# Moving the load of the constants behind the V, U and LoRA weights in a transformer layer

**Trace summary.** The page is one execution under the profiler, slowest core; times in us unless marked ns, Lnnn a source line. Parts: engine busy times, 40 slices in busy tenths (PEclk is TensorE's granted clock), DMA queues, the critical chain, the costliest instruction groups (busy, mean ns, idle before and its releaser), DMA issues.

```text
span 1087.7 us, 14323 instructions; the slowest of 8 cores (1058.1 to 1087.7 us)
## 1 busy us (share of the span) xinstructions
PE 791.7 (73%) x4402; PEld 383.2 (35%) x4402; DVE 324.1 (30%) x783; ACT 443.8 (41%) x740; POOL 36.9 (3%) x47
## 2 busy tenths in 40 slices
PE   0257778198889548888918888964888967777776
PEld 0023333044444224444404444422444423222222
DVE  1125532521221442221251222144222133333333
ACT  1112311177773047777107777413777711111111
POOL 2200032000000000000000000000000000000000
PEclk9999989555557855555955555695555578777778
DMA  4865444400000500000150000025000452222222
GB/s 99 146 100 133 118 82 88 71 2 1 1 2 11 92 15 2 1 1 2 27 89 1 2 1 1 2 48 97 11 2 1 79 126 87 78 77 78 77 78 97
DMA packets 57865, 55.02 MB, mean 51 GB/s; under 512 B 37967, under 2 KB 46175, under 8 KB 57727
## 3 DMA queue, kind: packets, MB, share of 16 engines
q10 hardware_dynamic: 9728, 33.56, 10.4%
q0 software_dynamic: 14272, 12.16, 7.9%
q1 hardware_dynamic: 33792, 8.39, 4.3%
HBM read 39.96 MB, written 8.39 MB: 44 GB/s over the span
## 4 chain that ended last, share of the span: by engine, by line
PE 58%; DMA 14%; DVE 13%; issue 8%; ACT 5%; POOL 1%; ACTq 1%; DVEq 1%; POOLq 0%; SPq 0%
PE psB L589 24%; PE psA L613 14%; PE psB L731 8%; PE psA L518 6%; DMA aS<-aS 5%; DMA aQK<-x 3%; ACT numb L604 3%; PE psB L518 3%; DVE tg_b L687 3%; DMA wg_bf<-w_gT 2%; DVE aS L749 2%; DVE vaug L752 2%; DMA aS<-w_qk 2%; ACT aS L745 2%; DVE aS L549 1%
## 5 line engine op out<-in xcount | busy, mean ns | idle before, releaser
L589 PE MATMUL psB<-aQK 65*128 65x512 bf16 x640 | 367.9, 616 | 43.1 <-DVE aS L526 42.5
L613 PE MATMUL psA<-vaug,numb 128*128 128x65 bf16 x2176 | 236.9, 244 | 114.7 <-ACT numb L604 104.6
L613 PEld LDWEIGHTS psA<-vaug,numb 128*128 128x128 bf16 x2176 | 184.3, 126 | 301.6 <-issue 232.7
L604 ACT ACTIVATE numb<-psB,biasc 128x512 bf16<-128x512 f32 (+1 forms) x320 | 187.2, 623 | 124.1 <-DVE psB L594 90.1
L604 ACT ACTIVATE numb<-psB,biasall 128x512 bf16<-128x512 f32 (+1 forms) x320 | 187.4, 623 | 60.7 <-PE psB L589 26.3
L594 DVE TENSOR_TENSOR psB<-psB,masktri 128x128 f32<-128x128 f32 x256 | 75.2, 298 | 314.1 <-PE psA L613 295.2
L434 PE MATMUL psA<-aW,xnT 128*128 128x512 bf16 x256 | 68.0, 420 | 49.2 <-DMA aW<-w_v 33.6
L589 PEld LDWEIGHTS psB<-aQK 65*128 65x128 bf16 x640 | 82.0, 129 | 60.3 <-issue 57.3
L731 PE MATMUL psB<-aW,xnT 128*128 128x512 bf16 x256 | 94.4, 549 | 0.0
L518 PE MATMUL psA<-xnT,aS 128*128 128x512 bf16 x256 | 65.0, 419 | 6.2 <-DVE attok L635 3.2
L749 DVE TENSOR_TENSOR aS<-psA,aS 128x1024 f32<-128x1024 f32 x16 | 19.6, 1224 | 130.8 <-ACT aS L745 130.8
(11 more groups left out here) (67 smaller groups left out, 432.9 us busy)
## 6 DMA issues: line engine op xcount, KB each, us to landing
aQK<-x ACTq DMA_DIRECT2D x16, 512.0 KB, 3.6
vaug<-x ACTq DMA_DIRECT2D x16, 512.0 KB, 4.2
y<-vaug ACTq DMA_DIRECT2D x16, 512.0 KB, 3.0
aS<-w_qk POOLq DMA_DIRECT2D x8, 512.0 KB, 6.3
aS<-aS ACTq DMA_DIRECT2D x32, 128.0 KB, 2.3
aW<-w_v POOLq DMA_DIRECT2D x8, 256.0 KB, 11.8
aW<-w_o POOLq DMA_DIRECT2D x1, 2048.0 KB, 16.4
aQK<-aS ACTq DMA_DIRECT2D x8, 256.0 KB, 2.9
```

What stands on the lines that cost most here:

```text
L589: top(lambda e, p=plo, t2=t, s2=s_, c2=cs: e.matmul(psB[:, p:p + CW], KT[s2][0:65, 128 * t2:128 * t2 + 128], QT[s2][0:65, c2:c2 + CW], sta ...
L604: sop(lambda e, p=plo, b=bap, o=pre, r2=rot: e.activation(numb[:, 512 * r2 + o:512 * r2 + CW], psB[:, p + o:p + CW], AF.Exp, bias=b, scale ...
L613: st=(t2 == 4 * cch2 + su): e.matmul(psA[:, 512 * su2:512 * su2 + 65], numb[:, 512 * r2 + 128 * su2:512 * r2 + 128 * su2 + 128], vaug[:, t ...
```

**Starting point.**

| | before |
|---|---|
| time, median of 2 runs | 1092.59 us (1089.17 to 1096.01) |
| time of the profiled execution | 1089.29 us |
| its span on the slowest core | 1087.7 us |
| spans of the eight cores | 1058.1 to 1087.7 us |
| TensorE busy | 791.7 us (73%) |
| ScalarE busy | 443.8 us (41%) |
| VectorE busy | 324.1 us (30%) |
| GpSimd busy | 36.9 us (3%) |
| granted TensorE clock, mean of the slowest core | 0.677 |

**Reference program.**

```python
xn = _layernorm(x, axis=-1)                  # x: (8, 2048, 1024)
# attention: 16 heads of 64, causal; two of four heads have RoPE on q and k,
# every second head has a decay of -|i-j| / exp(log_xi)
s = softmax(q @ k.T * dh ** (-0.5) + bias) @ v, heads joined, @ w_o
# ffn: base weight plus 8 gated LoRA experts of rank 16
gate = softmax(xn @ gate_w.T)
t = einsum('nh,erh->ner', xn, lora_U)
lora = einsum('ne,eor,ner->no', gate, lora_V, t)
g = silu(xn @ weight.T + lora / 16)
x = x + s * g
```

**Patch.** The seven constant loads and their barrier move from the head of GpSimd's program to behind the loads of w_v, w_uT and w_vlT. The loads of w_qk for the first group move behind them. The code of no operation is changed.

```diff
-    dma("gpsimd", posm, c_posm, "d_misc", writes=[("posm",)])
-    dma("gpsimd", masktri[:], c_masktri, "d_misc", writes=[("masktri",)])
-    dma("gpsimd", iotam[:], c_iotam, "d_misc", writes=[("iotam",)])
-    dma("gpsimd", identb[:], c_ident, "d_misc", writes=[("ident",)])
-    dma("gpsimd", trigC, c_trigC, "d_misc", writes=[("trigC",)])
-    dma("gpsimd", trigS, c_trigS, "d_misc", writes=[("trigS",)])
-    dma("gpsimd", invxi[:], logxi_h, "d_misc", writes=[("logxi",)])
-    P.op("gpsimd", lambda e: e.engine_nop(), reads=list(CONSTK), writes=list(CONSTK),
-         tag="constbar")
...
-    emit_wqk_dmas(0)
     wu_r = w_uT.rearrange("(dt p) f -> p dt f", p=128)
     dma("gpsimd", wu_bf.rearrange("p (dt f) -> p dt f", dt=DT), wu_r, "d_wu",
         writes=[("wu",)])
     dma("gpsimd", wvl_bf[:], w_vlT, "d_wvl", writes=[("wvl",)])
+    dma("gpsimd", posm, c_posm, "d_misc", writes=[("posm",)])
+    dma("gpsimd", masktri[:], c_masktri, "d_misc", writes=[("masktri",)])
+    dma("gpsimd", iotam[:], c_iotam, "d_misc", writes=[("iotam",)])
+    dma("gpsimd", identb[:], c_ident, "d_misc", writes=[("ident",)])
+    dma("gpsimd", trigC, c_trigC, "d_misc", writes=[("trigC",)])
+    dma("gpsimd", trigS, c_trigS, "d_misc", writes=[("trigS",)])
+    dma("gpsimd", invxi[:], logxi_h, "d_misc", writes=[("logxi",)])
+    P.op("gpsimd", lambda e: e.engine_nop(), reads=list(CONSTK), writes=list(CONSTK),
+         tag="constbar")
+    emit_wqk_dmas(0)
```

**Outcome.** New time over old: 1.0102, so slower.

The kernel after the change takes 1103.8 us (median of 11 runs, 1095.93 to 1116.93) against 1090.63 us before (median of 10 runs, 1087.86 to 1098.21). The ratio is 1.0102, with a 95% interval of 1.0071 to 1.0134: the change costs about 11 us, and by the interval 8 to 15. The two medians themselves lie 13.2 us apart. The profiled execution took 1095.93 us, the lowest of its 11 runs, so its first stage is read here and not its length. Runs in which one die ran at a lower clock than the other are left out of the ratio.

The account below looks back on a forecast made before the run. The prediction took the first 155 us as bound by ScalarE's wait for logxi, then a serial round of about 6 us a tile. Tile 5 starting 12 us later gave 1092.6 + 12 = 1104.6, predicted as 1104 us, range 1096 to 1113.

Parts of the forecast that it names:

- +12 us on the path: First stage: tile 5 starts at about 82 instead of 69.8 us, and everything behind it only moves.
- The gate copies: Head of GpSimd's program: eight copies start near 2 us, 1.80 plus 0.53 us a step; w_v starts near 20 us.
- Logxi was put near 50 us: Constants behind w_v, w_uT and w_vlT: logxi lands near 50 us, 38 later than before.
- the three terms: Transfers from w_v's start to logxi: 19.5 us for w_v, 4 for w_uT and w_vlT, 8 for the constants.
- Four tiles: First four tiles of x: 24.7 us from load to load, about 3 more for w_qk copies; fifth load at 75 us.
- The old stall: VectorE's wait before tile 5, first for w_v, then w_uT: 33 us that could swallow the delay.
- The strongest case for not slower: First stage: loads much faster without x beside them, logxi lands by 38 us, old stall swallows the delay; about 1092 us.

**Why the prediction was right.**

The main cause is ScalarE's order of work. Its first instruction, the exponential of logxi, waits for the last of the seven constants, and all loads of x are issued by ScalarE behind it. VectorE's first work on x stands behind the result of the same exponential. With the constants behind 2.5 MB of weights, the first load of x went out at 48.62 us instead of 11.90, and the stage that takes the tiles of x one after the other ended 11.5 us later in the median of the eight cores; the time rose by about 11 us (ratio 1.0102). Two runs show it. With every transfer of GpSimd left where the change put it and the exponential, its broadcast and the bias table made from it recorded behind the first stage, the kernel took 1086.89 us. With six constants back at the head and only the 64 bytes of logxi left behind the weights, and w_qk behind them, it took 1105.76 us, against 1085.86 us with w_qk alone behind. No run frees ScalarE and leaves VectorE waiting, so the share of each is not shown.

- The prediction was 1104 us, slower by 1%; the median is 1103.8. The sum had +12 us on the path, and the trace shows +11.3 from the fifth tile on (69.76 to 81.03 on the slowest cores) and +12.3 at the Q projection (157.00 to 169.31); in the median of the cores both are a little smaller, +10.9 and +11.5.
- That forecast and median agree to 0.2 us is partly chance. The sum started from 1092.6 us, and ten runs of the kernel before have a median of 1090.63. Two of its terms, named below, missed in opposite directions.
- The gate copies were put at 1.80 plus 0.53 us a step, and w_v's start at 20 us: the steps took 2.34 to 2.57 us and w_v started at 18.96, 0.5 us behind the last copy, for which it does not wait. The Trainium skill, "DMA: Bandwidth & Descriptors", section on the anatomy of a GpSimd transfer, gives about 2.0 us of fixed cost for one; waits of 1.80 to 2.01 us for 2 KB agree. With a load of x beside them, in the kernel before, such waits were 3.2 to 3.8 us.
- Logxi was put near 50 us, by w_v's start at 20, 19.5 us for w_v, 4 for w_uT and w_vlT and 8 for the constants. These add up to 51.5, and not the 50 that the prediction went on with; the barrier released ScalarE at 48.55. From w_v's start that is 29.6 us for the 31.5 of the three terms.
- Four tiles were taken as 24.7 us and 3 us more for w_qk beside the first loads: from first to fifth load they took 28.5 us (48.62 to 77.11) on the slowest core, so that term was 3.8 us there. Two rounds of 8.2 us carry it. In the median of the cores it was 2.0 us (26.7 against 24.8).
- The old stall was expected to swallow most of a delay of 38 us, and it did: VectorE's wait for the first V tile fell from 19.4 us to 0.32, and its wait for w_uT's result from 11.7 us to nothing. A delay of 36.7 us at the head came out as 11 us at the end.
- The strongest case for not slower, that logxi lands by 38 us, did not come: without x beside them the transfers of w_v, w_uT, w_vlT and the constants still needed 29.6 us from w_v's issue to the barrier.
- The prediction gave one sum for both halves of the change and no price for each: with w_qk behind w_uT and w_vlT and the constants left at the head the kernel took 1085.86 us, about 6 us less than before. So late constants cost about 17 us (6 below to 11 above), of which the later place of w_qk gave 6 back.

Where estimates failed is in the sizes expected of two later runs. With the exponential recorded later (first load of x at 1.05 us) and with logxi and iotam back at the head (first load at 3.64 us), gains of 17 and 16 us over the kernel before were expected, and about 3.6 (not clear of noise: ratio 0.9967, 0.9933 to 1.0002) and 7.7 came. The fifth tile did restart 14 and 16 us earlier in the median, but w_qk then lay beside the serial rounds, one of which took 9.1 us, and by the last load of x 9.4 and 10.6 us were left. With the exponential recorded later, the copy and the bias table took almost 2 us more right ahead of the Q projection. The Q projection started only 7.2 and 9.8 us ahead. With the exponential recorded later, a further 3.6 us of the lead went behind the start of the Q projection: in the profiled execution of that kernel this part took 930.4 us in the median of the cores, against 924.2 before, at a mean granted clock of 0.670 to 0.682 against 0.675 to 0.697. One profile of each does not settle why, and it stays open.

**What to carry to other kernels.**

Before a load is moved, look up the first instruction on each engine that needs it, what that engine issues behind it, and which other engines wait in turn for its result. In this kernel 1.1 MB of late constants with logxi and iotam early ended in a gain of 8 us, and 64 late bytes in a loss of 12.7: what counted was the place in the program of the instruction that waits, here on an engine that also issues the input's loads. A tiny operand of such an instruction belongs at the head of the queue, on a semaphore of its own and not behind a common barrier (first load of x at 3.64 us instead of 11.90), or the instruction belongs later. Then work out the delay against the next stall: 37 us at the head cost 11 here, since the old wait took the rest.

**What the runs showed of the hardware.**

The 64 bytes of logxi landed with the queue ahead of them: the transfer took 2 us from issue in an empty queue (1.60 to 3.57), 17.9 us behind w_v, w_uT and w_vlT (34.34 to 52.26), and 20.57 us with the other constants ahead of it too. The Trainium skill, "DMA: Bandwidth & Descriptors", section on queues, rings and completion order, says of transfers issued by SyncE and ScalarE that on each DMA engine descriptors are consumed in ring order and that the semaphore's increment lands only after every earlier write of that engine. Logxi goes through GpSimd's queue; its three times are in keeping with the same there, though they show when it landed and not the order inside the queue.

ScalarE issued nothing of its later, independent work while its head instruction waited for 48.55 us. The Trainium skill, "TensorE: Matmul & The Clock Gate", section on the array's architectural detail, calls the queues of ScalarE and VectorE strict FIFO, and this trace agrees.

On the slowest core of the kernel after, the two loads of x (512 KB) with a w_qk copy beside them took 5.7 us each, and the 14 behind them 3.4 to 4.4 us. From the issue of one w_qk copy to that of the next, which waits for it, were 8.7 us (48.88 to 57.54).
